# A recommendation tower: which one-hot tables are multiplied as plain fp32 rows

### What does this kernel compute?

```python
e = jnp.stack([tbl_0[ids[:, 0]], ..., tbl_26[ids[:, 26]]], axis=1)   # 512 x 27 x 128
dot = jnp.einsum('bnd,bmd->bnm', e, e)
z = dot.reshape(512, 27 * 27)[:, lower_triangle]                     # 351 pairs
h = jnp.concatenate([z, dense_ctx], axis=1)
h = jnp.maximum(h @ W_top1 + b_top1, 0.0)                            # 367 -> 512
h = jnp.maximum(h @ W_top2 + b_top2, 0.0)                            # 512 -> 256
y = h @ W_top3                                                       # 256 -> 1
```

### Which lines change?

`DIRECT` lists the positions, from zero, of the tables that are multiplied directly. The first stays; the sixth becomes split; the fifth and the eighth become direct. There are eight split tables after it, nine before. Everything else follows from the list.

```diff
-DIRECT = (0, 5)
+DIRECT = (0, 4, 7)
```

### What does the profiler show before the change?

One profiled execution on the slowest core, in us unless ns is written; L12 is line 12 of the kernel. 1 busy time (PEld: TensorE's weight loads), 2 busy tenths in 40 slices (PEclk: granted clock), 3 DMA queues, 4 the chain that ended last, 5 costly groups with the idle time before them and its releaser, 6 DMA issues.

```text
span 114.7 us, 3494 instructions
## 1 busy us (share of the span) xinstructions
PE 102.4 (89%) x1516; PEld 79.3 (69%) x1516; DVE 71.3 (62%) x118; ACT 58.8 (51%) x92; POOL 64.7 (56%) x72
## 2 busy tenths in 40 slices
PE   5999999999999999999798999889985889647992
PEld 5974486555765468888686897779774769546790
DVE  5393999999999999999999260171203520105300
ACT  5083999998998469999943032032100522303031
POOL 3777777677777777777877777776770000000000
PEclk9999999999999999999999999999999999999999
DMA  2989978795759628889632221221230000000000
GB/s 38 189 310 398 362 206 187 263 182 199 185 193 252 208 65 245 315 162 329 164 90 51 69 51 51 69 51 46 51 71 26 6 0 0 6 6 0 6 0 1
DMA packets 7637, 14.63 MB, mean 128 GB/s; under 512 B 2773, under 2 KB 3285, under 8 KB 7622
## 3 DMA queue, kind: packets, MB, share of 16 engines
q1 hardware_dynamic: 5574, 10.21, 30.8%
q0 software_dynamic: 2048, 4.20, 13.5%
HBM read 14.40 MB, written 0.00 MB: 126 GB/s over the span
## 4 chain that ended last, share of the span: by engine, by line
PE 38%; DVE 37%; issue 10%; DMA 6%; ACT 4%; SPq 2%; ACTq 0%; DVEq 0%
DVE hots L582 25%; PE psG L442 11%; DVE low L573 8%; PE psH L378 7%; DMA small<-smalls_dram 6%; PE psA L403 5%; DVE hots L590 2%; PE psT L312 2%; PE psA L422 2%; PE psH L355 2%; PE psH L356 2%; PE psA L355 2%; ACT h L655 1%; ACT h L643 1%; PE psT L389 1%
## 5 line engine op out<-in xcount | busy, mean ns | idle before, releaser
L293 POOL DMA_INDIRECT rows<-table_dram,idx x64 | 63.8, 997 | 20.9 <-issue 18.9
L582 DVE TENSOR_SCALAR hots<-spread,row_no 128x513 fp32r<-128x513 int32 x55 | 36.7, 742 | 1.9 <-DMA spread<-onehot_ids_dram 1.9
L339 PE MATMUL psG<-hots,high 128*128 128x512 f32 x58 | 24.8, 428 | 0.1
L340 PE MATMUL psG<-hots,low 128*128 128x512 f32 x58 | 22.9, 394 | 0.0
L442 PE MATMUL psG<-cols 128*32 128x27 f32 x1024 | 13.6, 195 | 5.7 <-issue 4.7
L442 PEld LDWEIGHTS psG<-cols 128*32 128x32 f32 x1024 | 11.3, 109 | 8.4 <-issue 6.5
L672 ACT ACTIVATE hots<-spread,row_neg 128x513 fp32r<-128x513 int32 x19 | 12.7, 720 | 5.6 <-DMA spread<-onehot_ids_dram 3.3
L339 PEld LDWEIGHTS psG<-hots,high 128*128 128x128 f32 x58 | 10.9, 188 | 6.7 <-DVE hots L582 4.9
L335 PE MATMUL psG<-hots,small 128*128 128x512 f32 x32 | 14.1, 592 | 0.0
L542 DVE STREAM_TRANSPOSE turned<-psG 128x864 f32<-128x864 f32 x4 | 4.3, 1083 | 15.0 <-PE psG L442 15.0
L630 ACT COPY cols<-psT 128x512 f32<-128x512 f32 (+1 forms) x14 | 7.9, 566 | 10.4 <-PE psT L312 10.4
(11 more groups left out here) (65 smaller groups left out, 105.7 us busy)
## 6 DMA issues: line engine op xcount, KB each, us to landing
small<-smalls_dram SPq DMA_DIRECT2D x9, 512.0 KB, 5.2
spread<-onehot_ids_dram SPq DMA_DIRECT2D x11, 261.0 KB, 4.8
rows<-table_dram,idx POOLq DMA_INDIRECT x64, 4.1
w<-w_dram SPq DMA_DIRECT2D x2, 512.0 KB, 6.7
small<-smalls_dram SPq DMA_DIRECT2D x1, 640.0 KB, 10.5
small<-smalls_dram SPq DMA_DIRECT2D x2, 256.0 KB, 4.9
w<-w_dram SPq DMA_DIRECT2D x1, 222.0 KB
idx<-ids_dram SPq DMA_DIRECT2D x1, 54.0 KB, 2.2
```

The source lines that it names most:

```text
L293: pool.indirect_dma_start(rows[:, t % ROW_TILES, s, :], None, tables[f], bass.IndirectOffsetOnAxis(ap=idx[:, t, f:f + 1], axis=0)).then_in ...
L339: nc.tensor.matmul(ps_lookup(i), high[:, s, c, :], chosen, start=(c == 0), stop=False)
L340: last = nc.tensor.matmul(ps_lookup(i), low[:, s, c, :], chosen, start=False, stop=(c == n - 1))
L582: nc.vector.tensor_scalar(hot(i, c)[:, 0, 0:WIDE], ids_of(i), row_of(row_no, i, c), None, ALU.is_equal).then_inc(hot_made_dve, 1)
```

### What were the times without the change?

| | |
|---|---|
| median of 3 runs (lowest, highest) | 117.15 us (116.22, 120.07) |
| profiled execution, own time | 116.54 us |
| its span | 114.7 us |
| TensorE busy | 102.4 us (89%) |
| VectorE busy | 71.3 us (62%) |
| ScalarE busy | 58.8 us (51%) |
| L582, one-hots on VectorE | 55 at 742 ns |
| L573, subtraction on VectorE | 9 at 1247 ns |
| L663, copy to `high` on ScalarE | 9 at 1075 ns |
| TensorE weight loads at L339, waiting for L582 | 4.9 us |
| small loads, issue to landing | 5.2 us median of nine, 10.5 us the slowest kind |
| granted TensorE clock | full in all slices |

### What was predicted before the run?

The prediction took TensorE to bound the lookups from the fifth table on, its halves ending at 61.0 us instead of 60.05. The whole 1.0 us was added to 117.15: about 118.2 us, range 116.6 to 119.8.

### Did it help?

The edit cost 1.6% of the run time.

| | before | after |
|---|---|---|
| first comparison, median | 118.12 us (4 executions) | 118.84 us (4) |
| ratio, 95% interval | | 1.0156 [1.009, 1.0222] |
| second comparison, median | 117.47 us (29) | 118.86 us (14) |
| ratio, 95% interval | | 1.0115 [1.0064, 1.0166] |
| profiled execution, own time (span) | 116.54 us (114.7) | 118.89 us (117.1) |

The change makes the kernel slower, by 1.2 to 1.6%. The ratios leave out executions in which TensorE was granted a lower clock for a while, and the medians do not, which is why the two differ a little. The second comparison is the unchanged "after" timed again (first experiment).

What follows compares the result with a forecast made beforehand.

Steps and rivals of the forecast that it cites:

- The two prices: Table lookups on TensorE: 3.78 us for a split table at its own pace, 6.87 us for a direct one.
- The engine that binds: From the fifth table on, TensorE, given 3.1 us more, sets the lookups; nothing paces the two half lookups.
- VectorE's lost gain: Last subtraction stays near 55.5 us, behind ScalarE's keeping of the seventh and eighth lookups; VectorE cannot use its 1.1 us.
- the sum: TensorE walked from the fifth table at 30.28 us to the halves' end at 61.0 us, against 60.05 before.
- the whole 1.0 us: Behind the halves only dependent work and no wait on gathers, so all 1.0 us reaches the kernel's end.
- The half lookups: Two half lookups behind the ninth table, unpaced, at 2.1 us each, ending at 61.0 us.
- The base: The time of the kernel before, 117.15 us, to which the forecast added 1.0 us.
- The stronger loss: Ninth table's load, after the fifth, takes 10.5 us, not 5.2: 120.2 us; chance of over 2% slower 0.19.
- the gain: TensorE finds the 3.1 us in its waits, VectorE's 1.1 us shows: 116.0 us; chance of over 2% faster 0.04.

Runs made afterwards that it cites:

- first experiment: The changed kernel timed again with no edit, against the kernel before: ratio 1.0115 [1.0064, 1.0166], 118.86 us against 117.47.

### Why the prediction named the right engine and the wrong size

The main cause: the change takes one split off VectorE and puts 3.1 us more on TensorE, and TensorE had only about 2.3 us of waits to put them in. The waits are read from the same work before and after: a split fifth table took 4.58 us before where an unpaced one takes 4.14, and the ninth table with the two first halves (of the tables that are looked up in two halves of the samples) took 9.82 us before and 7.93 after. With the longer way into a direct table (0.43 us behind the start of the transposes instead of 0.36) TensorE got 3.18 us more, so 3.18 - 2.33 = 0.85 us were left over: the lookups, from the transposes behind the fourth table to those behind the first halves, went from 29.97 to 30.82 us, and TensorE did not wait in them any more. Keeping both direct tables where the change puts them, but leaving 232 of the 512 samples out of the eighth table's products so that they took the time of a split table, brought these lookups to 28.83 us and the kernel to 0.9854 of the time before. This shows that TensorE's time is the cause.

**The two prices held.** The prediction took 3.78 us for a split table at TensorE's own pace and 6.87 us for a direct one. After the change the two direct tables took 38.31 - 31.44 = 6.87 and 53.90 - 47.03 = 6.87 us, and the sixth and seventh, split, 4.14 us each with their transposes, as two split tables did before. A direct chunk thus takes 6.87 / 8 = 0.86 us, and one of the two fp32r products of a split chunk 0.23 us from start to start, 3.7 times less. By the Trainium skill, page "FP8 and Floating Point Precision", section "TensorE Precision Notes", true FP32 takes four passes through the array; the measured 3.7 is near that if an fp32r product is one pass, which no run here shows.

**The engine that binds held.** The prediction said that TensorE, walked forward from the fifth table, would not be paced by VectorE any more, and that VectorE could not use its 1.1 us. The trace after has no wait on TensorE from 31.44 to 61.83 us. The prediction laid VectorE's lost gain to ScalarE, which copies the last table only after it has kept the eighth lookup. That wait was there, 1.24 us ahead of the last subtraction, but it was not what cost: with the copy done earlier the wait was gone and the lookups still took 30.82 us. TensorE was simply busy.

**The step that failed is the sum.** The prediction had TensorE finish the first halves at 61.0 us against 60.05 us before, put what is added behind this point at nothing, and let "the whole 1.0 us" reach the end: 117.15 + 1.0, about 118.2 us. The measured time, 118.84 us, lies inside its range of 116.6 to 119.8 us, but the slowdown is clear of noise at 1.56% and 1.15% in two comparisons, against 0.9% forecast. The half lookups were mis-sized (2.1 us, measured 1.87), the way from the lookups to the first dot product was put at nothing more (measured 0.20 us more), and two smaller readings were off:

- The half lookups were priced at 2.1 us, from a second half, which stands between dot products; unpaced first halves took (61.83 - 58.08) / 2 = 1.87 us, so 0.45 us too much for two.
- The start of the transposes before was taken from the chain, 60.05 us, where TensorE's timeline has 59.89 us, and the 0.43 us ahead of a direct table were taken as 0.36 us, so 0.16 us and, for two tables, 0.14 us too little. In all the lookups grew by 0.85 us, not 1.0.
- ScalarE behind the lookups was left out. Its program keeps the ninth lookup, then makes the one-hots of the second halves, and only then keeps the first halves, which the first dot product needs: it started 0.10 us after that copy both before and after. From 58.27 to 62.25 us this took ScalarE 3.98 us; TensorE, no longer paced, needed 3.75 us for the two first halves (58.08 to 61.83 us). So ScalarE came 0.42 us behind the start of TensorE's transposes; before, it waited for TensorE and came 0.20 us behind them (60.09 against 59.89 us). The first dot product came 1.10 instead of 0.90 us behind the transposes: 0.20 us more. With the last table's copy made ahead of the eighth lookup's eviction it was still 1.08 us, so this is ScalarE's order behind the ninth table and not a delay by the eighth.
- The base was a median of three executions, and the start is not steady. Up to the fourth transposes, where TensorE's work is the same in both kernels, it took 29.92 us in the profile before, and 31.01 and 30.24 us in two profiles after; the first loads landed earlier or later. This was 1.09 of the 2.4 us between the two spans, and would be taken for the change's if only the spans were compared.

Together the traces show 0.85 + 0.20 = 1.05 us for the change, which is 0.9% of the 116.5 us of the profiled execution before. That the forecast 1.0 us lies so close is luck: 0.45 us too much was set off by 0.30 us too little and by the 0.20 us left out. The 0.9% lies inside the interval of the second comparison, 0.64 to 1.66%, and at the lower edge of the first, 0.9 to 2.2%. The rest, 0.3 us to the 1.15% and 0.8 us to the 1.56%, is found in no stretch of the traces, and its cause stays open: the dot products and layers took 53.9 us before, 54.2 us after, and 54.2 us when the second direct table was only moved from sixth to fifth, so they show no loss by the change.

**The stronger loss did not come.** The prediction feared that the ninth table's load, now released only when TensorE is through the fifth, would land late and hold VectorE. The load was issued at 38.51 us, ScalarE copied that table at 44.72 us with no wait, and VectorE subtracted it at 46.87 us right behind its one-hots. **Nor did the gain.** The 116.0 us for the case that TensorE would find all 3.1 us in its waits needs the extra TensorE time to vanish; with the eighth table's products cut to a split table's time the kernel did fall to 0.9854 of the time before, and then the lookups were 1.14 us shorter than before, the size of the saved subtraction.

### What carries over to other kernels?

When work moves from one busy engine to another, lay the receiving engine's timeline out at fixed marks and count only its waits as room: here 3.1 us went into 2.3 us of waits. Then look for who follows the receiving engine: once TensorE was no longer paced, ScalarE's own order (one-hots of the second halves ahead of keeping the first halves) added 0.2 us that TensorE's sum did not hold. Keeping the first halves earlier was not tried. For effects near 1%, compare the stretch that the change touches between two marks in the traces, since the start alone differed by 1.1 us between two profiles.

### What did the runs show of the hardware?

When the changed kernel was profiled a second time, TensorE stood still for 2.42 us among the dot products of the last tile, where it waited for nothing that the profile shows (its chain of waits):

```profile
102.08 2.42 issue
```

and the clock fell behind it (busy us of PE, PEld, DVE, ACT and POOL in the stretch, then the granted clock):

```profile
104.00:108.00 4.00, 3.49 (x104) 3.44 (x105) 1.90 (x3) 0.52 (x1) 0.00 (x0) 0.62 0.01 4
```

The sixteen layer products there, L403, took 3.32 us, against 2.05 us in the first profile of the changed kernel, where the same pause was 1.87 us and the clock stayed at full. A mean of 0.62 over the stretch is a mix of the two levels, 2.4 and 1.2 GHz; from 105 to 108 us it was 0.50, the lower one. With the last table's copy made earlier, the pause at this place was again 2.42 us, the granted clock again fell to 0.50 behind it, and the products took 3.66 us. In the three other profiles the pause was 1.87 us (before, and with the eighth table cut) and 2.14 us (one direct table moved), the clock stayed at full and the products took 2.05 us.

In all six profiles the instruction queue moved one packet of about 0.02 MB some 2.5 us before TensorE went on from this pause. That loading instructions is the cause is not shown, nor why the pause differs.
